# A graph network's update gate by seven block products, and the next x loaded later

## The chip, the cores and the metric

The kernel runs on one core of one Trainium2 chip. The metric is the device time of one execution in microseconds (us), the median of three runs.

## The reference

For 8 graphs of 1024 nodes and 256 features, three steps of a gated network, then a residual and a layer norm. Both aggregations use the same matrix, so its two halves of each weight can be added first.

```python
h = x
for _ in range(3):
    a_in = jnp.einsum('nm,bmd->bnd', adj, h)
    a_out = a_in
    av = jnp.concatenate([a_in, a_out], axis=-1)
    z = sigmoid(_lin(av, w3_w, w3_b) + _lin(h, u3_w, u3_b))
    r = sigmoid(_lin(av, w4_w, w4_b) + _lin(h, u3_w, u3_b))
    hv = tanh(_lin(av, w5_w, w5_b) + _lin(r * h, u5_w, u5_b))
    h = (1.0 - z) * h + z * hv
x = _layernorm(x + h, axis=-1)
```

## The kernel before

**Numbers.** Every float32 operand is a high part of TensorE's float32r type and a low part, so each product of two 128-blocks and 512 columns is three matmuls (high by high, low by high, high by low). `_hi` copies are made on ScalarE (ACT), `_lo` differences on VectorE (DVE).

**Turns.** The graphs go in four pairs, and a pair takes six turns, `pos` 0 to 5: each graph has three steps, and the pair's two graphs alternate. `turns` writes the order out by hand on each engine; semaphores alone join them. `pos` 0 is the last step of the pair before's odd graph, `pos` 5 that of the even one: there the kernel also adds x (`residual`), takes `statistics` and `variances` on DVE, and POOL (GpSimd) scales the rows and stores them. In those two turns DVE also turns the next x by blocks (`blocks_of_next_x`: four stream transposes from `x_in` to `x_res`), and SP sends the blocks with 16 small transfers to `hT` (`exchange_to_features`). Once they have landed, SP loads the x of the residual to `x_res` (`load_x_res`), as the blocks no longer need it.

**A turn on TensorE (PE).** First 84 matmuls: the aggregate of h for the next step, by seven block products instead of eight (products P1 to P7, of Strassen's kind, in the order P1, P2, P6, P5, P7, P3, P4). Their results end as four quarters C of the aggregate. The matrix's quarters A11 and A22 (2 MB each, high and low) take turns in one home, `STREAM`, and are reloaded each turn (`saved`). Then the gates. The quarter of outputs for chunk c of nodes and half a of features has a PSUM bank: RY, RW, RZ, RX for the gate r and then z, VY, VW, VZ, VX for the candidate.

**Split turns.** In the 16 turns with `pos` 1 to 4 (`splits`), the products of C with w4 (gate r) and w5 (candidate) are also made by seven products instead of eight. `quarter` issues one of them (three matmuls). Its operands are blocks of the weights or their sums (`weight_sums`, which lies over `x_in`), and C or its sums D, which DVE makes (`D_whole`) and splits (`D_lo`), in the home of the matrix's fourth sum, S4, which is reloaded behind. Since a product goes into two or more outputs, ACT copies partial results aside (`s_kept`, the order in `KEPT`) and DVE adds them (`s_whole`, order in `WHOLE`). The update gate z needs w3: its bank holds r's sum, to which `do_Z` adds the product with `dz` = w3 - w4 after r is read. `do_Z` takes all eight products, 12 matmuls for each chunk. `V_from_h` adds the candidate's product with r*h (`rh`, `rh_hi`, `rh_lo`), 12 matmuls for each chunk.

**DVE in the second half of `pos` 5**, in this order: `sums_of_nodes`, `rh(0)`, `late_node_lo`, `rh(1)`, `residual`, `statistics`, `variances`, `rh_lo(0)`, `rh_lo(1)`, `update`. `V_from_h(c)` on PE waits for `rh_lo(c)`.

## Time and profile before

| | us |
|---|---|
| median of 3 runs | 1129.8 (1129.06 to 1130.62) |
| the profiled execution, its own time | 1129.4 |
| its span in the trace | 1127.6 |
| PE busy in it | 1112.2 |
| DVE busy | 898.9 |
| ACT busy | 608.7 |
| POOL busy | 74.2 |

The span is what the trace covers, from the first to the last record; the time of the execution is 1.8 us longer. PE's granted clock is 0.996 of full speed over the span. A matmul's record lasts 389 ns, but the next one starts before it ends; the distance of their starts is what counts.

### The profile page before, as it was taken

What the parts mean: (1) busy time and instruction counts of PE and PEld (TensorE: products, weight loads), DVE (VectorE), ACT (ScalarE), POOL (GpSimd) and SP (SyncE); (2) the same over time, 40 slices, a digit from 0 to 9 for tenths busy, and PEclk for the clock granted to TensorE, in tenths of its full rate; (3) what the DMA queues carried; (4) which work ended last, traced back from release to release, by engine and by line L of the source; (5) the groups of instructions that cost most, each with busy time, mean ns of one, the idle gap of its engine ahead of it and who ended that gap; (6) DMA issues with size and microseconds to landing.
All of it is one profiled execution on the core that took longest, in us unless ns stands there. A gap on an engine that the chain in (4) does not pass through costs nothing.

```text
span 1127.6 us, 14323 instructions
## 1 busy us (share of the span) xinstructions
PE 1112.2 (99%) x5049; PEld 924.9 (82%) x5049; DVE 898.9 (80%) x1228; ACT 608.7 (54%) x1003; POOL 74.2 (7%) x100
## 2 busy tenths in 40 slices
PE   9999999999999999999999999999999999999995
PEld 8987888888888888888888888888888888888884
DVE  6998877878878778788786877887877878778776
ACT  6656465564444655655444556466444464655632
POOL 1000000000303000000032000000030300000004
PEclk9999999999999999999999999999999999999998
DMA  9574644656666456466654764643757556446642
GB/s 302 202 258 146 202 144 128 187 186 182 236 179 218 147 160 187 149 187 208 203 171 137 254 187 149 188 159 114 237 167 230 210 180 196 145 119 191 183 148 75
DMA packets 113532, 204.42 MB, mean 181 GB/s; under 512 B 9894, under 2 KB 27824, under 8 KB 112816
## 3 DMA queue, kind: packets, MB, share of 16 engines
q1 hardware_dynamic: 111120, 195.86, 55.4%
q0 software_dynamic: 2064, 7.35, 1.6%
q8 instruction: 40, 0.66, 0.2%
q14 instruction: 36, 0.29, 0.1%
q10 hardware_dynamic: 272, 0.26, 0.1%
HBM read 155.19 MB, written 15.73 MB: 152 GB/s over the span
## 4 chain that ended last, share of the span: by engine, by line
PE 93%; DVE 5%; ACT 1%; DMA 1%; issue 0%; SPq 0%; POOLq 0%; POOL 0%; DVEq 0%
PE slot L586 37%; PE slot L576 21%; PE slot L602 13%; PE slot L774 11%; PE slot L616 8%; PE slot L641 2%; DVE node_tiles L1199 1%; DMA h_nodes<-in_adj_dram 1%; DVE adj_ops L1199 0%; DVE adj_sums L1199 0%; PE slot L657 0%; DVE agg L1199 0%; ACT adj_ops L879 0%; DVE held L1205 0%; DVE x_in L1202 0%
## 5 line engine op out<-in xcount | busy, mean ns | idle before, releaser
L586 PE MATMUL slot<-adj_ops,node_tiles 128*128 128x512 f32 x1380 | 320.8, 389 | 0.2 <-issue 0.2
L586 PEld LDWEIGHTS slot<-adj_ops,node_tiles 128*128 128x128 f32 x1380 | 258.9, 188 | 54.7 <-issue 0.6
L586 PE MATMUL slot<-adj_sums,node_tiles 128*128 128x512 f32 x552 | 128.9, 389 | 0.0
L576 PE MATMUL slot<-agg,dzT_hi 128*128 128x512 f32 x384 | 126.0, 389 | 0.0
L586 PEld LDWEIGHTS slot<-adj_sums,node_tiles 128*128 128x128 f32 x552 | 103.6, 188 | 21.5
L774 PE MATMUL slot<-agg,u5T_hi 128*128 128x512 f32 x368 | 117.0, 389 | 0.0
L879 ACT ACTIVATE held<-slot 128x512 f32<-128x512 f32 x69 | 41.3, 599 | 95.1 <-PE slot L586 92.4
L972 ACT ACTIVATE rbuf<-slot,bias 128x512 f32<-128x512 f32 x96 | 61.1, 686 | 56.6 <-PE slot L774 50.0
L1205 DVE TENSOR_TENSOR rbuf<-rbuf,hT 128x1024 f32<-128x1024 f32 (+1 forms) x48 | 57.1, 1189 | 37.6 <-ACT rbuf L972 37.6
L616 PE MATMUL slot<-node_tiles,u3T_hi 128*128 128x512 f32 x256 | 86.7, 389 | 0.1
L576 PEld LDWEIGHTS slot<-agg,dzT_hi 128*128 128x128 f32 x384 | 72.1, 188 | 15.0
L774 PEld LDWEIGHTS slot<-agg,u5T_hi 128*128 128x128 f32 x368 | 69.1, 188 | 14.3
L879 ACT ACTIVATE node_tiles<-held 128x512 fp32r<-128x512 f32 x92 | 55.5, 632 | 46.4 <-PE slot L586 36.8
L1499 DVE TENSOR_TENSOR rbuf<-rbuf,hT 128x1024 f32<-128x1024 f32 x48 | 58.4, 1217 | 25.4 <-ACT rbuf L951 25.4
L602 PE MATMUL slot<-adj_ops,weight_sums 128*128 128x512 f32 x288 | 78.4, 389 | 0.2 <-DVE adj_ops L1199 0.2
L540 POOL TENSOR_TENSOR rstd<-var_eps,minus_half 128x8 f32<-128x8 f32 (+1 forms) x8 | 13.9, 1735 | 976.9 <-DVE var_eps L1366 976.9
L879 ACT ACTIVATE node_tiles<-hT 128x1024 fp32r<-128x1024 f32 x48 | 50.8, 1058 | 46.9 <-PE slot L586 42.0
L576 PE MATMUL slot<-agg,dzT_lo 128*128 128x512 f32 x192 | 74.7, 389 | 0.0
L774 PE MATMUL slot<-agg,u5T_lo 128*128 128x512 f32 x184 | 71.6, 389 | 0.0
L958 ACT ACTIVATE slot<-slot,bias 128x512 f32<-128x512 f32 x96 | 58.8, 649 | 19.8 <-PE slot L576 19.8
L879 ACT ACTIVATE agg<-rbuf 128x512 fp32r<-128x512 f32 x92 | 53.1, 624 | 30.1 <-PE slot L576 29.3
L1199 DVE TENSOR_TENSOR agg<-rbuf,agg 128x512 fp32r<-128x512 f32 x92 | 59.2, 685 | 8.0 <-ACT agg L879 8.0
(162 smaller groups left out, 2004.4 us busy)
## 6 DMA issues: line engine op xcount, KB each, us to landing
adj_ops<-saved_A SPq DMA_DIRECT2D x45, 2048.0 KB, 10.0
adj_ops<-saved_S SPq DMA_DIRECT2D x16, 2048.0 KB, 8.7
h_nodes<-rbuf SPq DMA_DIRECT2D x368, 64.0 KB, 5.7
x_in<-in_x_dram SPq DMA_DIRECT2D x7, 1024.0 KB, 11.7
hT<-x_res SPq DMA_DIRECT2D x112, 64.0 KB, 2.0
x_res<-in_x_dram SPq DMA_DIRECT2D x7, 1024.0 KB, 5.7
out_dram<-x_res POOLq DMA_DIRECT2D x7, 1024.0 KB, 11.4
saved_A<-adj_ops SPq DMA_DIRECT2D x2, 2048.0 KB, 14.8
```

Of the source, the lines that this page charges most:

```text
L576: last = nc.tensor.matmul(ps[:, a, :], s, m, start=opens and n == 0, stop=closes and n == len(todo) - 1, skip_group_check=continues)
L586: last = nc.tensor.matmul(ps, node[:, low, cols], mov[:, k, :], start=not adds and k == n == 0, stop=k == KC - 1 and n == 2, skip_group_ch ...
L602: last = nc.tensor.matmul(ps, stationary(low), moving_[mov], start=opens and n == 0, stop=n == 2, skip_group_check=True)
L616: last = nc.tensor.matmul(ps, w_["u3"][:, k, a * P:(a + 1) * P], moving(c, low)[:, k, :], start=opens and k == n == 0, stop=k == DT - 1 an ...
L641: last = nc.tensor.matmul(cols(slot[c][:, a, :]), node[:, s], cols(mov[:, m]), start=(k == 0 and n == 0), stop=(k == KT - 1 and n == 2))
L774: last_ = nc.tensor.matmul(ps[:, a, :], s["u5"][:, k, a * P:(a + 1) * P], agg[:, c, low, k, :], start=False, stop=k == DT - 1 and n == 2, ...
L879: return nc.scalar.activation(dst, src, ACT.Copy)
L958: gate = nc.scalar.activation(slot[2 + c][:, a, :], slot[2 + c][:, a, :], ACT.Sigmoid, bias=bias[:, 0, a:a + 1])
L972: return nc.scalar.activation(gates(c)[:, a, :], slot[c][:, a, :], ACT.Tanh, bias=bias[:, 2, a:a + 1])
L1199: return nc.vector.tensor_tensor(dst, src, hi.bitcast(F32), ALU.subtract)
L1205: return nc.vector.tensor_tensor(dst, one, other, ALU.subtract)
L1499: nc.vector.tensor_tensor(like_h(gates(c)), like_h(gates(c)), chunk(i, c), ALU.mult).then_inc(s_rh, 1)
```

## The change

- **Gate z.** In split turns z's 24 matmuls with `dz` become seven quarters, 21 matmuls, put between those of w4 and w5. The sums of `dz`'s blocks are made once, on POOL (`sums_of_dz`), in the first split turn, into `dz_sums`, which lies over `x_res`; they are saved, and POOL reloads them after each odd graph's store.
- **Partial results.** ACT copies four more of them aside in a split turn, three of them into `x_res` (`kept_Z1`, `kept_Z5`, `kept_Z6`), and DVE makes six more additions. The chunk-quarter C of (0, 1) is no longer split in these turns (one copy of ACT and one difference of DVE fewer).
- **S4** is reloaded by two transfers, its high half after V's last quarter and its low half after z's sums.
- **The next x** for `pos` 5 is no longer loaded at the end of `pos` 4, but in `pos` 5 behind A22's reload, and DVE turns its blocks behind C's low parts. `rh_lo(0)` now comes ahead of `residual` there.

```diff
-DONE = ("R1", "V1", "R5", "R6", "V5", "V6")
-KEPT = ("R1", "R5", "V1", "R6", "V5", "R7", "V6", "V7")
-WHOLE = ("RY", "RW", "VY", "VW")
+DONE = ("R1", "Z1", "R5", "R2", "R6", "Z5", "Z6", "V5", "Z7", "V1", "V6", "V2")
+KEPT = ("R1", "Z1", "R5", "r10", "R6", "Z5", "Z6", "V5", "r00", "R7", "Z7", "V1", "V6", "V7")
+WHOLE = ("Z11", "RY", "RW", "Z5", "VY", "VW", "Z0", "Z1")
...
+        kept_Z1 = kept_Z5 = dz_part[2]
+        kept_Z6 = dz_part[3]
...
+                if pos == POS - 1 and not last:
+                    load_x_in(2 * p + 2)
...
                 if not prepare:
                     sp.wait_ge(s_res_free, n + 1)
+                    sp.wait_ge(s_whole, nth_whole(4 * p + POS - 2, "Z1"))
                     load_x_res(n)
...
                     sp.wait_ge(s_Va, nth(g, 1))
-                    sp.wait_ge(s_whole, nth_whole(4 * p + pos, "VW"))
-                    sp.dma_start(whole_home(S4), saved_S4).then_inc(s_S4, DMA)
-                if pos == POS - 2 and not last:
-                    load_x_in(2 * p + 2)
+                    sp.dma_start(home(S4, 0).bitcast(F32), saved_S4[:, 0]).then_inc(s_S4, DMA)
+                    sp.wait_ge(s_whole, nth_whole(4 * p + pos, "Z1"))
...
+                    if n % 2:
+                        pool.dma_start(both_dz, saved_dz).then_inc(s_dz_in, DMA)
                     nc.gpsimd.memset(large_home[:], 0.0).then_inc(s_res_free, 1)
...
+            def sums_of_dz():
+                pool.wait_ge(s_prep, 2 * EXCHANGE)
+                pool.wait_ge(s_D_lo, 2)
+                whole, total = dz_part[3], dz_part[1]
+                nc.gpsimd.tensor_tensor(whole, w_hi["dz"][:].rearrange("p a o -> p (a o)").bitcast(F32),
+                                        w_lo["dz"][:].rearrange("p a o -> p (a o)").bitcast(F32), ALU.add
+                                        ).then_inc(s_dz, 1)
+                blocks = whole.rearrange("p (a o) -> p a o", a=DT)
+                A11, A12, A21, A22 = (blocks[:, it, ot * P:(ot + 1) * P] for ot in range(DT) for it in (1, 0))
+                S1_w, S2_w, S3_w, S4_w = (total[:, i * P:(i + 1) * P] for i in range(4))
+                pool.wait_ge(s_dz, 1)
+                nc.gpsimd.tensor_tensor(S1_w, A21, A22, ALU.add).then_inc(s_dz, 1)
+                nc.gpsimd.tensor_tensor(S3_w, A11, A21, ALU.subtract).then_inc(s_dz, 1)
+                pool.wait_ge(s_dz, 3)
+                nc.gpsimd.tensor_tensor(S2_w, S1_w, A11, ALU.subtract).then_inc(s_dz, 1)
+                pool.wait_ge(s_dz, 4)
+                nc.gpsimd.tensor_tensor(S4_w, A12, S2_w, ALU.subtract).then_inc(s_dz, 1)
+                pool.wait_ge(s_dz, 5)
+                nc.gpsimd.tensor_scalar(dz_sums[0], total, 1.0, None, ALU.mult).then_inc(s_dz, 1)
+                pool.wait_ge(s_dz, 6)
+                nc.gpsimd.tensor_tensor(dz_sums[1], total, dz_sums[0].bitcast(F32), ALU.subtract).then_inc(s_dz, 1)
+                pool.wait_ge(s_dz, 7)
+                pool.dma_start(saved_dz, both_dz).then_inc(s_dz_saved, DMA)
+                pool.wait_ge(s_dz_saved, DMA)
...
-                    quarter(VX, "w5", 1, C_parts(1, 1)).then_inc(s_split, 1)
+                    quarter(VX, "dz", 1, C_parts(1, 1)).then_inc(s_split, 1)
...
+                    pe.wait_ge(s_dz, 7)
+                    if p:
+                        pe.wait_ge(s_dz_in, DMA * p)
+                    quarter(VZ, "dz", 5, D_parts(1)).then_inc(s_split, 1)
+                    pe.wait_ge(s_kept, nth_kept(k, "Z1"))
+                    quarter(VX, "dz", 6, D_parts(2), opens=False).then_inc(s_split, 1)
                     pe.wait_ge(s_D, 4 * k)
                     quarter(VY, "w5", 5, D_parts(1)).then_inc(s_split, 1)
-                    pe.wait_ge(s_kept, nth_kept(k, "V1"))
-                    quarter(VZ, "w5", 2, C_parts(1, 0), opens=False)
                     pe.wait_ge(s_kept, nth_kept(k, "R6"))
                     pe.wait_ge(s_D_lo, nth_D(k, 3))
                     quarter(RX, "w4", 7, D_parts(3), opens=False).then_inc(s_R, 1)
+                    pe.wait_ge(s_kept, nth_kept(k, "Z6"))
+                    quarter(VX, "dz", 7, D_parts(3), opens=False).then_inc(s_split, 1)
                     pe.wait_ge(s_kept, nth_kept(k, "V5"))
                     quarter(VY, "w5", 3, C_parts(0, 0), opens=False)
-                    quarter(VX, "w5", 6, D_parts(2), opens=False).then_inc(s_split, 1)
+                    pe.wait_ge(s_kept, nth_kept(k, "r00"))
+                    quarter(RY, "dz", 3, C_parts(0, 0), opens=False).then_inc(s_Z, 1)
                     pe.wait_ge(s_kept, nth_kept(k, "R7"))
                     S_block(RX, 1, 1, False).then_inc(s_S, 1)
+                    pe.wait_ge(s_kept, nth_kept(k, "Z7"))
+                    quarter(VX, "w5", 1, C_parts(1, 1)).then_inc(s_split, 1)
                     pe.wait_ge(s_D_lo, nth_D(k, 4))
                     quarter(RX, "w4", 4, D_parts(4), opens=False).then_inc(s_R, 1)
+                    pe.wait_ge(s_whole, nth_whole(k, "Z11"))
+                    quarter(RZ, "dz", 2, C_parts(1, 0), opens=False)
+                    pe.wait_ge(s_kept, nth_kept(k, "V1"))
+                    quarter(VX, "w5", 6, D_parts(2), opens=False).then_inc(s_split, 1)
+                    quarter(VZ, "w5", 2, C_parts(1, 0), opens=False).then_inc(s_split, 1)
+                    pe.wait_ge(s_r, nth(g, 1))
+                    quarter(RX, "dz", 4, D_parts(4), opens=False).then_inc(s_Z, 1)
                     pe.wait_ge(s_kept, nth_kept(k, "V6"))
                     quarter(VX, "w5", 7, D_parts(3), opens=False).then_inc(s_Va, 1)
-                    do_Z(0)
+                    pe.wait_ge(s_whole, nth_whole(k, "VY"))
+                    pe.wait_ge(s_rh_lo, nth4(g, 0, 1))
+                    V_block(0, 0)
                     pe.wait_ge(s_kept, nth_kept(k, "V7"))
                     quarter(VX, "w5", 4, D_parts(4), opens=False).then_inc(s_Va, 1)
-                    do_Z(1)
-                    pe.wait_ge(s_whole, nth_whole(k, "VY"))
                     pe.wait_ge(s_whole, nth_whole(k, "VW"))
-                    V_from_h(0)
+                    V_block(0, 1).then_inc(s_V, 1)
                     V_from_h(1)
...
                     D_hi(1)
-                    C_hi(0, 1, Y)
                     act.wait_ge(s_P[4], g)
                     C_hi(1, 0, X)
                     act.wait_ge(s_split, nth_split(k, "R1"))
                     copy(RZ, RX).then_inc(s_kept, 1)
                     act.wait_ge(s_D, 4 * k - 2)
                     D_hi(2)
+                    act.wait_ge(s_res_free, n + 1)
+                    act.wait_ge(s_split, nth_split(k, "Z1"))
+                    copy(kept_Z1, VX).then_inc(s_kept, 1)
                     act.wait_ge(s_split, nth_split(k, "R5"))
                     copy(RW, RY).then_inc(s_kept, 1)
                     act.wait_ge(s_D, 4 * k)
                     D_hi(3)
                     D_hi(4)
-                    act.wait_ge(s_split, nth_split(k, "V1"))
-                    act.wait_ge(s_C_lo[0][1], g + 1)
-                    copy(VZ, VX).then_inc(s_kept, 1)
...
+                    act.wait_ge(s_split, nth_split(k, "R2"))
+                    r_of(1, 0).then_inc(s_kept, 1)
+                    T1_T2_hi()
                     act.wait_ge(s_split, nth_split(k, "R6"))
                     copy(kept_R6, RX).then_inc(s_kept, 1)
+                    act.wait_ge(s_split, nth_split(k, "Z5"))
+                    act.wait_ge(s_whole, nth_whole(k, "Z11"))
+                    copy(kept_Z5, VZ).then_inc(s_kept, 1)
+                    act.wait_ge(s_dz, 5)
+                    act.wait_ge(s_split, nth_split(k, "Z6"))
+                    copy(kept_Z6, VX).then_inc(s_kept, 1)
                     act.wait_ge(s_split, nth_split(k, "V5"))
                     copy(VW, VY).then_inc(s_kept, 1)
                     act.wait_ge(s_whole, nth_whole(k, "RY"))
-                    r_of(0, 0)
+                    r_of(0, 0).then_inc(s_kept, 1)
                     act.wait_ge(s_R, nth(g, 0))
                     copy(kept_R7, RX).then_inc(s_kept, 1)
+                    act.wait_ge(s_split, nth_split(k, "Z7"))
+                    copy(kept_Z7(), VX).then_inc(s_kept, 1)
+                    act.wait_ge(s_whole, nth_whole(k, "RW"))
+                    r_of(0, 1).then_inc(s_r, 1)
+                    act.wait_ge(s_split, nth_split(k, "V1"))
+                    copy(VZ, VX).then_inc(s_kept, 1)
+                    act.wait_ge(s_Z, nth(g, 0))
+                    act.wait_ge(s_rh, nth(g, 0))
+                    rh_hi_of(0)
+                    act.wait_ge(s_R, nth(g, 1))
+                    r_of(1, 1).then_inc(s_r, 1)
                     act.wait_ge(s_split, nth_split(k, "V6"))
                     copy(kept_V(0), VX).then_inc(s_kept, 1)
-                    act.wait_ge(s_whole, nth_whole(k, "RW"))
-                    r_of(0, 1).then_inc(s_r, 1)
-                    act.wait_ge(s_R, nth(g, 1))
-                    r_of(1, 0)
-                    r_of(1, 1).then_inc(s_r, 1)
                     act.wait_ge(s_Va, nth(g, 0))
                     copy(kept_V(1), VX).then_inc(s_kept, 1)
-                    T1_T2_hi()
-                    act.wait_ge(s_Z, nth(g, 0))
-                    rh_hi(0)
-                    z(0)
+                    act.wait_ge(s_rh, nth(g, 1))
+                    rh_hi_of(1)
                     B21_B22_hi()
-                    act.wait_ge(s_Z, nth(g, 1))
-                    rh_hi(1)
-                    z(1)
                     for c in range(CHUNKS):
                         act.wait_ge(s_V, nth(g, c))
                         for a in range(DT):
                             candidate(c, a).then_inc(s_cand, 1)
+                        act.wait_ge(s_whole, nth_whole(k, f"Z{c}"))
+                        z_of(c)
...
-                    if fresh and prepare:
+                    if fresh and prepare and pos == 0:
...
                     C_lo(1, 0, X)
+                    if fresh and prepare and pos:
+                        blocks_of_next_x()
...
-                    C_lo(0, 1, Y)
                     dve.wait_ge(s_D, 4 * k)
                     D_lo(3)
-                    D_lo(4)
                     sums_of_nodes()
                     node_operand_lo("B11", natural(0, 0, fresh))
+                    dve.wait_ge(s_kept, nth_kept(k, "r10"))
+                    add(RZ, RZ, kept_Z1).then_inc(s_whole, 1)
+                    node_operand_lo("T1", by_feature(held_1))
                     dve.wait_ge(s_kept, nth_kept(k, "R6"))
                     add(RY, RY, kept_R6).then_inc(s_whole, 1)
+                    node_operand_lo("T2", by_feature(held_2))
+                    D_lo(4)
                     dve.wait_ge(s_kept, nth_kept(k, "R7"))
                     add(RW, RW, kept_R7).then_inc(s_whole, 1)
+                    T3_sum()
+                    rh(0)
+                    dve.wait_ge(s_Z, nth(g, 0))
+                    add(RY, RY, kept_Z5)
+                    add(RW, RW, kept_Z5).then_inc(s_whole, 1)
+                    rh_lo(0)
                     dve.wait_ge(s_kept, nth_kept(k, "V6"))
                     add(VY, VY, kept_V(0)).then_inc(s_whole, 1)
-                    rh(0)
+                    rh(1)
                     dve.wait_ge(s_kept, nth_kept(k, "V7"))
                     add(VW, VW, kept_V(1)).then_inc(s_whole, 1)
-                    rh(1)
-                    node_operand_lo("T1", by_feature(held_1))
-                    node_operand_lo("T2", by_feature(held_2))
-                    T3_sum()
-                    rh_lo(0)
+                    rh_lo(1)
+                    dve.wait_ge(s_whole, nth_whole(k, "Z5"))
+                    add(RY, RY, kept_Z6)
+                    add(RW, RW, kept_Z7()).then_inc(s_whole, 1)
+                    dve.wait_ge(s_Z, nth(g, 1))
+                    add(RX, RX, kept_Z7()).then_inc(s_whole, 1)
                     node_operand_lo("B21", natural(1, 0, fresh))
                     node_operand_lo("B22", natural(1, 1, fresh))
-                    rh_lo(1)
...
                     late_node_lo()
                     rh(1)
+                    if pos == 0:
+                        residual(n)
+                    rh_lo(0)
                     if pos == POS - 1:
                         residual(n)
                         dve.wait_ge(s_res, nth(n, 1))
                         statistics(x_res, range(KT))
                         variances(n, range(KT), KT * n)
-                    if pos == 0:
-                        residual(n)
-                    rh_lo(0)
                     if pos == 0:
```

TensorE in a split turn, from the third weight quarter of w4 to the candidate's last product (`dz_sums` holds the sums of dz's blocks, `agg` is C, `adj_ops` here D). Before:

```order
L602 MATMUL slot<-adj_ops,weight_sums 128x512 x3
L576 MATMUL slot<-agg,dzT_hi 128x512
L576 MATMUL slot<-agg,dzT_lo 128x512
L576 MATMUL slot<-agg,dzT_hi 128x512 x2
L576 MATMUL slot<-agg,dzT_lo 128x512
...
L602 MATMUL slot<-adj_ops,w5T_hi 128x512
L602 MATMUL slot<-adj_ops,w5T_lo 128x512
L602 MATMUL slot<-adj_ops,w5T_hi 128x512
```

The same place now:

```order
L653 MATMUL slot<-agg,weight_sums 128x512 x3
L653 MATMUL slot<-adj_ops,weight_sums 128x512 x3
L653 MATMUL slot<-adj_ops,dz_sums 128x512 x6
L653 MATMUL slot<-adj_ops,weight_sums 128x512 x6
L653 MATMUL slot<-adj_ops,dz_sums 128x512 x3
L653 MATMUL slot<-agg,weight_sums 128x512 x3
L653 MATMUL slot<-agg,dz_sums 128x512 x3
```

The long runs of `dzT` are gone, and the first quarter with `dz_sums` stands 36 matmuls behind the first one of w4.

DVE in `pos` 5, from the last add of the aggregate to the small vectors of the variance (`x_res<-x_in` are the four block transposes, `agg<-rbuf,agg` is `rh_lo`). Before:

```order
L1220 STREAM_TRANSPOSE x_res<-x_in 128x512 x4
L1202 TENSOR_TENSOR slot<-held,slot 128x512
...
L1199 TENSOR_TENSOR agg<-slot,agg 128x512 x2
L1205 TENSOR_TENSOR held<-x_in 128x512
...
L1499 TENSOR_TENSOR rbuf<-rbuf,hT 128x1024
...
L1202 TENSOR_TENSOR x_res<-x_res,h_nodes 128x8x128 x2
```

And now:

```order
L1299 TENSOR_TENSOR slot<-held,slot 128x512
...
L1296 TENSOR_TENSOR agg<-slot,agg 128x512 x2
...
L1317 STREAM_TRANSPOSE x_res<-x_in 128x512 x4
L1302 TENSOR_TENSOR held<-x_in 128x512
...
L1599 TENSOR_TENSOR rbuf<-rbuf,hT 128x1024
...
L1296 TENSOR_TENSOR agg<-rbuf,agg 128x512
...
L1299 TENSOR_TENSOR x_res<-x_res,h_nodes 128x8x128 x2
```

The transposes stand behind four more rows, right ahead of the node sums, and the first `rh_lo` stands ahead of the residual's two additions.

## Rows read from the trace of the kernel before

**Rows 1.** The page, part 1: busy time and share by engine, over the whole span.

```profile
PE 1112.2 (99%) x5049; PEld 924.9 (82%) x5049; DVE 898.9 (80%) x1228; ACT 608.7 (54%) x1003; POOL 74.2 (7%) x100
```

**Rows 2.** Waits of PE: who was waited for, us in total, times, longest.

```profile
PE slot L866 <- DVE h_nodes L1202: 3.2, 2, 2.6
...
PE slot L602 <- DVE adj_ops L1199: 0.2, 1, 0.2
```

**Rows 3.** Engines in a stretch of about a turn: busy us, instructions, clock, DMA.

```profile
160.00:205.00 45.00, 45.00 (x200) 37.24 (x200) 35.94 (x47) 26.46 (x45) 0.00 (x0) 1.00 0.52 164
```

**Rows 4.** The chain that ended last, one split turn: start us, us, what.

```profile
159.98 19.04 PE slot L586 x84
...
204.86 19.04 PE slot L586 x84
```

**Rows 5.** Timeline of ACT, the same split turn.

```profile
187.22 0.60 ACT L879 ACTIVATE rbuf<-slot 128x512 f32<-128x512 f32 x1 [2.72 <-PE slot L602]
...
191.11 0.68 ACT L1110 ACTIVATE rbuf<-slot,bias 128x512 f32<-128x512 f32 x1
...
196.06 1.15 ACT L879 ACTIVATE agg<-rbuf 128x512 fp32r<-128x512 f32 x2 [0.60 <-PE slot L576]
```

**Rows 6.** Timeline of DVE, the last turn of the second pair.

```profile
536.52 2.48 DVE L1220 STREAM_TRANSPOSE x_res<-x_in 128x512 f32<-128x512 f32 x4
...
542.59 0.68 DVE L1205 TENSOR_TENSOR held<-x_in 128x512 f32<-128x512 f32 x1
...
555.27 2.36 DVE L1202 TENSOR_TENSOR x_res<-x_res,h_nodes 128x1024 f32<-128x1024 f32 x2 [0.51 <-DMA x_res<-in_x_dram]
...
561.36 1.30 DVE L1199 TENSOR_TENSOR agg<-rbuf,agg 128x512 fp32r<-128x512 f32 x2
```

**Rows 7.** Timeline of SP, the same turn.

```profile
549.47 0.38 SPq L424 DMA_DIRECT2D x_res<-in_x_dram  x1
```

**Rows 8.** The chain: the start of the turn behind two last turns.

```profile
295.98 16.32 PE slot L586 x72
...
568.51 19.04 PE slot L586 x84
```

**Rows 9.** DVE: the first pair's residual, and the second pair's transposes one turn later.

```profile
283.30 2.36 DVE L1202 TENSOR_TENSOR x_res<-x_res,h_nodes 128x1024 f32<-128x1024 f32 x2 [1.08 <-DMA x_res<-in_x_dram]
...
582.75 2.48 DVE L1220 STREAM_TRANSPOSE x_res<-x_in 128x512 f32<-128x512 f32 x4
```

**Rows 10.** All waits: DVE for the residual's x: us in total, times, longest.

```profile
DVE x_res L1202 <- DMA x_res<-in_x_dram: 5.6, 6, 1.6
```

**Rows 11.** DVE in the first split turn.

```profile
89.13 0.69 DVE L1199 TENSOR_TENSOR adj_ops<-adj_whole,adj_ops 128x512 fp32r<-128x512 f32 x1
...
92.67 0.68 DVE L1199 TENSOR_TENSOR adj_ops<-adj_whole,adj_ops 128x512 fp32r<-128x512 f32 x1
```

**Rows 12.** PE in the same turn.

```profile
89.97 0.93 PE L602 MATMUL slot<-adj_ops,weight_sums 128*128 128x512 f32 x3 [0.16 <-DVE adj_ops L1199]
...
96.58 1.52 PE L602 MATMUL slot<-adj_ops,weight_sums 128*128 128x512 f32 x6
```

**Rows 13.** POOL by shape: busy us, mean ns.

```profile
L549 POOL TENSOR_SCALAR x_res<-x_res,rstd,shift 128x256 f32<-128x256 f32 x56 | 44.6, 812 | 0.8
...
L543 POOL TENSOR_TENSOR shift<-minus_mean,rstd 128x4 f32<-128x4 f32 x1 | 0.2, 203 | 0.1
```

**Rows 14.** Timeline of POOL: the second pair's store after its last turn.

```profile
571.68 0.96 POOL L553 DMA_DIRECT2D out_dram<-x_res  x1 [0.30 <-POOL x_res L549]
581.89 0.15 POOL L556 MEMSET large_home<- 128x72 f32 x1 [9.25 <-DMA out_dram<-x_res]
```

**Rows 15.** Timeline of POOL: the memset behind the first pair's odd store.

```profile
360.07 0.15 POOL L556 MEMSET large_home<- 128x72 f32 x1 [10.73 <-DMA out_dram<-x_res]
```

**Rows 16.** The last store, alone on the queues: us to landing.

```profile
DMA to landing us min/median/max: 5.1/5.1/5.1
```

**Rows 17.** Timeline of PE, first turn of the second pair.

```profile
312.55 3.00 PE L586 MATMUL slot<-adj_ops,node_tiles 128*128 128x512 f32 x12 [0.24 <-issue]
```

More of the change, by code:

```diff
@@ L128, in gnn_program @@
         x_in = sb("x_in", [P, KT, D])
+        with nc.sbuf_tensor("dz_sums", [P, KT, D], F32R) as dz_sums_in:
+            pass
         x_res = sb("x_res", [P, KT, D])
@@ L469, in turn @@
                     sp.dma_start(whole_home(STREAM), saved[1]).then_inc(s_A22, DMA)
+                if pos == POS - 1 and not last:
+                    load_x_in(2 * p + 2)
+                if pos == POS - 1 and last:
+                    for c in range(CHUNKS):
+                        for h in range(2):
+                            sp.dma_start(last_tiles(c, h), last_rows(x, c, h)).then_inc(s_xin, DMA)
                 if pos == 1:
@@ L500, in turn @@
                     sp.wait_ge(s_Va, nth(g, 1))
[L501 to L508 removed]
+                    sp.dma_start(home(S4, 0).bitcast(F32), saved_S4[:, 0]).then_inc(s_S4, DMA)
+                    sp.wait_ge(s_whole, nth_whole(4 * p + pos, "Z1"))
+                    sp.dma_start(home(S4, 1).bitcast(F32), saved_S4[:, 1]).then_inc(s_S4, DMA)
                 if pos == POS - 1 and not last:
@@ L598, in stationary @@
                         return (w_hi[w], w_lo[w])[low][:, a, o * P:(o + 1) * P]
-                    return sums_of(weight_sums_in[:], w, low)[:, total[m] * P:(total[m] + 1) * P]
+                    cols = slice(total[m] * P, (total[m] + 1) * P)
+                    return dz_sums[low][:, cols] if w == "dz" else sums_of(weight_sums_in[:], w, low)[:, cols]
                 for n, (low, mov) in enumerate(((0, 0), (1, 0), (0, 1))):
@@ L733, in block_products @@
                     pe.wait_ge(s_op_lo["B22"], g)
-                    pe.wait_ge(s_S4, DMA * (1 + 4 * p + max(pos - 1, 0)))
+                    pe.wait_ge(s_S4, DMA * (1 + 2 * (4 * p + max(pos - 1, 0))))
                     block_product(Y, "B22", home(S4, 0), home(S4, 1), adds=True).then_inc(s_P[3], 1)
```

40 lines of the change are left out of this document (32 added, 8 removed).

## The prediction

> **What bounds the kernel now.** I read the page's busy times first: PE is busy for 1112.2 us of the span of 1127.6 us, DVE for 898.9 [rows 1]. PE's own waits come next: the longest in total is 3.2 us, at the very end, and a wait for DVE's D comes to 0.2 us [rows 2]. The stretch of one split turn shows PE busy for all of 45 us at full clock, beside 35.9 us of DVE and 26.5 us of ACT [rows 3]. The chain that ended last is PE from turn to turn: a split turn lasts 204.86 - 159.98 = 44.88 us [rows 4]. The code gives it 84 matmuls for the aggregate and 114 for the gates, 198, so one costs 44.88/198 = 0.2267 us. Each matmul less is a gain of that, and each wait that reaches PE is a loss in full; other engines count only through such waits.
>
> **1. The matmuls.** A split turn drops three, and there are 16 of them: 48 x 0.2267 = **10.9 us less**.
>
> **2. The copies and additions in split turns.** I count from the start of the turn's first weight quarter, in matmuls of 0.2267 us. DVE gets six additions more and one difference less, 5 x about 0.7 = 3.5 us, so some 39.4 us of a turn of 44.2; ACT gets four copies more and one less, 3 x 0.6 = 1.8 us, some 28.3. Both stay below PE, so order decides. The tightest place is z's fourth quarter, matmul 78 (17.68 us): it needs r of chunk 1 whole. ACT gets there by a chain that starts when w5's first quarter ends, a record's tail behind matmul 66, at about 15.16: the copy of V1 (0.60 us alone, some 0.50 to the next start [rows 5]), two copies of r*h (1.15 us for both, about 1.06 to the next start by the last row there), and r's sigmoid (0.68, the middle row). 15.16 + 0.50 + 1.06 + 0.69 = 17.41, and with 0.15 us from the end of a DVE result to PE's start (a D that ended at 89.13 + 0.69 = 89.82 let PE start at 89.97 [rows 11, 12]) 17.56. That is 0.12 us ahead. By the same count the partial results of V6 and V7 and of VY and VW come 0.3 to 0.4 us ahead. I take **0**; if ACT is 0.2 us slower there, it is 16 x 0.1 to 0.2, at most 3 us. The end of DVE's list moves some 0.7 us into the next turn, which DVE's wait for P7 there covers. The half of C that is no longer split comes off DVE and ACT, which is no gain by itself.
>
> **3. The sums of dz, once.** POOL starts them when D's second low part is done in the first split turn: 92.67 + 0.68 = 93.35 [rows 11]. PE wants them 36 matmuls into the weight part. The row of six matmuls at 96.58 stands at matmul 33 [rows 12], so that is 96.58 + 3 x 0.2267 = 97.26. In these 3.9 us POOL has seven instructions in a chain: three of 512 columns and four of 128, two of which run one behind the other without a wait. The nearest row is its scaling of 256 columns, 812 ns beside a busy DVE [rows 13]. By columns: 3 x 1.62 + 4 x 0.41 = 6.5, and 0.1 us for each of the waits, 7.2 us. It ends at 100.6, so PE waits **3.4 us**, once. From below: the four small ones at 0.20 us, as the multiplication of four columns [rows 13], and the large ones at two thirds of the row's time a column, 3 x 1.1, with gaps some 4.4 us: a wait of 0.5. From above: two inputs at twice the one-input time and four small ones at 0.81: 3 x 3.25 + 4 x 0.81 = 13 us, a wait of 9.1. I stay near the row, as its operation also reads scalars and DVE is as busy.
>
> The Trainium skill (GPSIMD Engine Reference, section 3.1) gives 4497 ns for a two-input addition of 2048 float32 columns; by its rate the 512-wide ones are an estimated 1.1 us each and the wait would be about 1 us instead of 3.4. The same page's specifications say that POOL shares its SBUF interface with DVE, and this speaks for the slower rate beside a busy DVE. No row of before has this operation.
>
> **4. The next x, in three last turns.** Here I expect the change to give its gain back. Before, the block transposes start at 536.52; now they stand where the node sums began, at 542.59 [rows 6], because C's low parts wait for PE's last product. That is 6.07 us later. Everything behind it is a chain without slack: the 16 block transfers, their landing, the load of the residual's x, issued at 549.47 [rows 7], and DVE's residual, which at 555.27 started on that load's landing (0.51 us of waiting [rows 6]). The residual waited so six times [rows 10]. So it starts at 561.34. Residual, statistics and variances take 561.36 - 555.27 = 6.09 us [rows 6], and `rh_lo(1)` still stands behind them: it starts at 567.43, and its first half ends (0.69 us later, half of the pair's 1.30 and a tail) at 568.12. PE can go on at 568.27. It wants to at the start of the last 12 matmuls, 568.51 - 0.16 - 2.72 = 565.63 (the chain's times are 0.16 us behind the matmul's start) [rows 8]. **PE waits 2.6 us.** The same in the first pair: the residual at 283.30 + 6.07, and 6.94 more = 296.31, against 295.98 - 2.88 = 293.10, 3.2 us [rows 8, 9]. For the third pair I take the second's. Together **8.4 us**. `rh_lo(0)`, moved ahead, is in time. Bounds: 7.5 (the first pair's transfers, one of which was slow, go as in the second) to 9.5 (the load of x delays h's exchange as well). In the fourth pair the next x isn't prepared: 0.
>
> **5. What POOL does with it.** The variance is 6.1 us late, so POOL's store starts later: 571.68 + 6.1 = 577.8 in the second pair, 6.8 us into the next turn, which itself starts 2.6 us late. DVE's transposes in that turn wait for the store. It took 581.89 - 571.68 = 10.2 us beside A22's reload and h's exchange [rows 14], but 5.1 us alone [rows 16]. At 10.2 us the transposes start at 581.89 + 6.1 + 0.2 = 588.2, 17.1 us into a turn that starts at 571.1, where they now start 14.2 us into theirs (582.75 [rows 9]). C's low part that PE wants next ends 5.4 us behind their start (541.9, one difference ahead of 542.59, against 536.52 [rows 6]), at 22.5, and PE wants it after 96 matmuls, at 21.8: with 0.15 to pass it on a loss of 0.9 us. In the first pair the turn waits longer, so some 1.5 to 2: in all three up to 3.8. As A22's reload is half done when the store now starts, I take 8 us and **0** for PE, with 3.8 as the upper end.
>
> The Trainium skill (DMA: Bandwidth & Descriptors, Queues, rings and completion order) says that each DMA engine goes round between the queues that have work: POOL's store then has half the rate while A22 lasts, and nearly all later. By this the price is the 0 that I take; by an unchanged store it is 3.8.
>
> **6. A small gain.** In the first pair's next turn PE waited for A22: 312.55 - (295.98 + 16.32) = 0.25, and 12 matmuls took 3.00 instead of 2.72 [rows 8, 17], 0.5 us. As the store now comes later, **0.5 less**. POOL's reload of dz's sums, half a store's bytes, is issued where the memset stood, at 360.07 in the first pair [rows 15]; PE wants it 36 matmuls into a weight part that starts at 295.98 + 0.5 + (204 + 84) x 0.2267 = 361.8, so at 369.9. The 9.8 us between them cover it, as twice its bytes took 10.2 in company [rows 14]; what it exceeds them by would be lost three times.
>
> **The sum.** -10.9 + 0 + 3.4 + 8.4 + 0 - 0.5 = +0.4 us. Against the profiled execution's own 1129.4 us (1.8 beside its span) that is 1129.8. The median of before is 0.4 higher, so in its terms 1130.2, and I say **1130**.
>
> **The rivals.**
> - *The sums on POOL take long.* Every two-input instruction at twice the row: 13 us, so a wait of 9.1. 1130.2 + 5.7 = 1135.9, slower. It decides for slower from a chain of 9.3 us on, when PE waits 5.5 us and the sum passes +2.3. For it: POOL was never measured here on two wide inputs, and DVE is at it all the time. Against: the row already has DVE beside it.
> - *The store does not get shorter*, +3.8: 1134.0. For it: 10.2 us beside other transfers [rows 14]. Against: 5.1 us alone [rows 16].
> - *ACT's chain to z's fourth quarter is late in every split turn*, by 0.2 us: +3.2, 1133.4. For it: 0.12 us of slack. Against: all its links are from rows of the same turn.
> - *POOL is quick*: a wait of 0.5 for 3.4, 1127.3, faster.
> - *The last turns don't wait*, because x's load lands much sooner than I shift it, or the transposes find an earlier place: 1130.2 - 8.4 = 1121.8. Against it: the residual waited for its load's landing in all six turns that have one [rows 10].
>
> **How the numbers follow.** My forecast 0.40; long POOL sums 0.14; a long store 0.13; late ACT 0.08; quick POOL 0.15; no wait in the last turns 0.10. A measurement of this kernel tells no change from 0.2%, 2.3 us, so from 1127.5 to 1132.1. Faster: 0.15 + 0.10 = 0.25. Slower: 0.14 + 0.13 + 0.08 = 0.35. Same: 0.40. Range: from 1125.5, below quick POOL, leaving out the case without waits, to 1136, the top of long POOL sums; the likeliest case's own is 1128 to 1132.
>
> **What the profile after would show.** (1) 21 matmuls fewer than 24 in z and turns of 44.2 us for `pos` 1 to 4 without waits of PE; wrong if PE waits for ACT's r there. (2) One wait of PE for POOL's sums before the first quarter with `dz_sums`, 3.4 us. (3) In three turns a wait of PE for `rh_lo` just ahead of the last 12 matmuls, 2.5 to 3.2 us, with DVE before it at residual and statistics. (4) `large_home`'s memset no later than 15.5 us into the next turn, and no wait of PE for C's low parts. The forecast falls if (3) isn't there, or if (2) is above 6 us.

## The result: 9.6 us slower, outside the range

| | before | after |
|---|---|---|
| median of 4 runs, one chip, us | 1129.62 (1129.06 to 1130.62) | 1139.20 (1137.59 to 1139.91) |
| profiled execution's span | 1127.6 | 1138.1 |
| PE's granted clock over the span | 0.996 | 0.989 |

The ratio is 1.0082, interval 1.0069 to 1.0095: slower by 0.7 to 1.0%. The forecast was 1130, the range up to 1136.

**The profile after.** The page's busy times answer to [rows 1]:

```profile
PE 1109.5 (97%) x5001; PEld 921.4 (81%) x5001; DVE 951.7 (84%) x1308; ACT 629.5 (55%) x1051; POOL 81.5 (7%) x111
```

There are 48 matmuls fewer, but PE is busy only 2.7 us less (1112.2 to 1109.5), where 10.9 were expected. So it is not waits alone: some matmuls got slower. PE's waits (who was waited for, us in total, times, longest) answer to [rows 2]:

```profile
PE slot L825 <- DVE agg L1296: 7.9, 3, 3.2
PE slot L942 <- DVE h_nodes L1299: 4.7, 2, 4.1
PE slot L653 <- POOL dz_sums L602: 4.3, 1, 4.3
```

L825 is `V_from_h` waiting for `rh_lo(1)`, three times; L653 is the first quarter with `dz_sums`, once. The chain of the first pair's `pos` 5 shows how the first comes about:

```profile
253.82 19.05 PE slot L636 x84
...
274.13 1.31 DVE x_res L1317 x2
...
285.96 2.01 DMA hT<-x_res
...
288.13 5.45 DMA x_res<-in_x_dram
...
293.69 0.11 DVE x_res L1299
...
296.43 2.38 DVE stats L1444 x7
...
299.78 0.70 DVE agg L1296
...
300.53 4.62 PE slot L825 x12
305.15 0.93 PE slot L636 x4
```

Late transposes, 16 transfers, the residual's x, residual, statistics, `rh_lo(1)`, PE: link by link as forecast. But the turn takes 305.15 - 253.82 = 51.33 us, 5.1 over the 46.24 of before (249.74 to 295.98 there), and the wait is 3.2. The last rows say why: 12 matmuls took 4.62 us, not 2.72. PE by microsecond (columns: length of the stretch, busy us with the matmuls started, granted clock, DMA share, GB/s):

```profile
300.00:301.00 1.00, 0.47 (x2) 1.00 1.06 338
301.00:302.00 1.00, 1.00 (x5) 0.57 0.17 51
302.00:303.00 1.00, 1.00 (x4) 0.50 0.00 0
303.00:304.00 1.00, 1.00 (x3) 0.50 0.00 0
304.00:305.00 1.00, 1.00 (x5) 0.73 0.00 0
305.00:306.00 1.00, 1.00 (x6) 1.00 0.00 0
```

After the wait PE was granted 0.50, its 1.2 GHz level, and then 1.00, 2.4 GHz, again. That cost 4.62 - 2.72 = 1.9 us. All four waits were followed by such a stretch; the kernel before has none between its start and its end. The one for POOL, from the chain of the first split turn:

```profile
102.31 6.67 PE slot L653 x21
108.98 1.36 PE slot L667 x6
110.34 1.81 PE slot L653 x8
```

21 matmuls in 6.67 us, where 21 x 0.2267 = 4.76: 1.9 again.

**The account of the spans:** fewer matmuls -10.9; POOL's sums 4.3 + 1.9; the three `pos` 5 turns 5.09 + 4.24 + 4.05 = 13.4, of which 7.9 are waits and 5.5 half clock (1.9, 1.9 and 1.7); the last turn to the end 63.0 for 61.3, +1.7; the gap at A22 -0.5; the start of the kernel about +0.5. Sum +10.4, measured 1138.1 - 1127.6 = 10.5.

### The profile page after: what moved, and what is told of

Its sections match the earlier page's. It is cut to its first block, busy times and chain, and to the rows that moved or that the text cites. A ratio compares the mean times of both kernels' runs of the same rounds, so it can differ in the third digit from the quotient of the medians.

```text
span 1138.1 us, 14504 instructions
## 1 busy us (share of the span) xinstructions
PE 1109.5 (97%) x5001; PEld 921.4 (81%) x5001; DVE 951.7 (84%) x1308; ACT 629.5 (55%) x1051; POOL 81.5 (7%) x111
## 4 chain that ended last, share of the span: by engine, by line
PE 81%; DVE 9%; SPq 4%; DMA 2%; issue 1%; POOL 1%; ACT 1%; DVEq 0%; POOLq 0%
PE slot L636 35%; PE slot L653 20%; PE slot L667 7%; PE slot L825 6%; PE slot L626 6%; PE slot L903 4%; SPq L460 2%; PE slot L692 2%; DMA x_res<-in_x_dram 1%; SPq L451 1%; DVE stats L1444 1%; DVE node_tiles L1296 1%; DVE adj_ops L1296 1%; DVE agg L1296 1%; DVE x_res L1299 1%
## 5 line engine op out<-in xcount | busy, mean ns | idle before, releaser
L825 PE MATMUL slot<-agg,u5T_hi 128*128 128x512 f32 x240 | 82.0, 406 | 7.9 <-DVE agg L1296 7.9
L653 PE MATMUL slot<-adj_ops,weight_sums 128*128 128x512 f32 x288 | 79.4, 394 | 0.2 <-DVE adj_ops L1296 0.2
L1296 DVE TENSOR_TENSOR node_tiles<-held,node_tiles 128x512 fp32r<-128x512 f32 x92 | 63.4, 696 | 3.8 <-ACT node_tiles L955 3.8
L653 PEld LDWEIGHTS slot<-adj_ops,weight_sums 128*128 128x128 f32 x288 | 54.9, 191 | 12.0 <-issue 0.6
L955 ACT ACTIVATE adj_ops<-adj_whole 128x512 fp32r<-128x512 f32 x64 | 38.6, 626 | 46.9 <-DVE adj_whole L1302 46.9
L825 PEld LDWEIGHTS slot<-agg,u5T_hi 128*128 128x128 f32 x240 | 47.2, 197 | 19.2 <-DVE agg L1296 9.1
L1323 DVE STREAM_TRANSPOSE rbuf<-hT 128x1024 f32<-128x1024 f32 x46 | 57.2, 1243 | 5.5 <-issue 3.4
L1396 DVE TENSOR_TENSOR rbuf<-rbuf,slot 128x1024 f32<-128x1024 f32 x46 | 56.2, 1222 | 4.8
## 6 DMA issues: line engine op xcount, KB each, us to landing
out_dram<-x_res POOLq DMA_DIRECT2D x7, 1024.0 KB, 11.3
```

The source lines that it names most:

```text
L653: last = nc.tensor.matmul(ps, stationary(low), moving_[mov], start=opens and n == 0, stop=n == 2, skip_group_check=True)
L825: last_ = nc.tensor.matmul(ps[:, a, :], s["u5"][:, k, a * P:(a + 1) * P], agg[:, c, low, k, :], start=False, stop=k == DT - 1 and n == 2, ...
L955: return nc.scalar.activation(dst, src, ACT.Copy)
L1296: return nc.vector.tensor_tensor(dst, src, hi.bitcast(F32), ALU.subtract)
L1323: nc.vector.transpose(by_blocks(gates(c).rearrange("p r n -> p (r n)")), by_blocks(hT[i][:, 2 * c:2 * c + 2, :, :].rearrange("p r a n -> p ...
L1396: nc.vector.tensor_tensor(gates(c), gates(c), slot[2 + c][:], ALU.mult).then_inc(s_step, 1)
```

## The experiments

The theory after the result (A): the late x makes PE wait in three turns, POOL's sums once, and each such wait is followed by matmuls at half clock. The rivals: the half clock, or some of the time, belongs to the new z itself; or only the waits belong to x. "Before" is run beside each; its medians lay between 1129.45 and 1130.11.

**1. x early again.** The changed kernel with the load of x back at the end of `pos` 4, behind S4's low half, and its transposes back ahead of C's low parts.

```diff
-                if pos == POS - 1 and not last:
+                if pos == POS - 2 and not last:
                     load_x_in(2 * p + 2)
...
-                    if fresh and prepare and pos == 0:
+                    if fresh and prepare:
                         blocks_of_next_x()
...
-                    if fresh and prepare and pos:
-                        blocks_of_next_x()
```

> The changed kernel with the next x loaded and transposed where the kernel before does it (the four last tiles stay late). Theory A (the late x makes PE wait in three turns, and PE then runs about 3.4 us at half clock, 1.9 us more each time): the three turns of `pos` 5 go from 51.33, 50.48 and 50.29 us back to 46.24, their half clock and their waits are gone, 13.4 us less, about 1125.7. Rival B (only the waits are owed to x; the half clock has another cause in the new z): the waits go, 7.9 us, and the half clock stays, about 1131. Rival C (the early x meets the new order of S4's reload and costs split turns something): above 1128 with turns over 44.2 us.

Measured 1130.71 (1129.13 to 1132.54), ratio to before 1.0009, interval 1.0000 to 1.0018; span 1127.3. So 8.5 us come back by medians, 10.8 by spans, and not 13.4. The median alone is rival B's number, but the trace isn't B's: no matmul behind the three waits ran at a clock under 1.00, and the twelve took 3.04 us. The turns of `pos` 5 are 47.20 (523.99 to 571.19), for 46.24 expected. PE still waits there:

```profile
PE slot L653 <- POOL dz_sums L602: 4.3, 1, 4.3
PE slot L825 <- DVE agg L1296: 1.9, 3, 0.6
```

DVE's part of the chain tells what for:

```profile
288.74 0.64 ACT agg L955
...
289.41 0.05 DVE agg L1296
...
290.62 2.37 DVE x_res L1299 x2
```

The residual (L1299) starts when `rh_lo(0)` is done, and that waits for ACT's r*h, which waits for PE. The change put `rh_lo(0)` ahead of `residual`. All split turns behind the first stay at 44.20, so rival C falls.

**2. x late, in the kernel before.** Only the moves of x (the load and the last tiles behind A22's reload, the transposes behind `C_lo(1, 0, X)`, `rh_lo(0)` ahead of `residual`), z still by eight products.

```diff
-                if pos == POS - 2 and not last:
+                if pos == POS - 1 and not last:
                     load_x_in(2 * p + 2)
...
+                    if fresh and prepare and pos:
+                        blocks_of_next_x()
...
+                    rh_lo(0)
...
                         residual(n)
```

> The kernel before with the late x alone: load, last tiles and transposes where the change has them, z still by eight products. Theory A: three waits of 2.3 to 3.2 us, each followed by half clock, +13.4; the last turn +1.6 for the tiles; -0.5 at A22: about 1144. Rival B (half clock comes from the new z): +7.9 and the rest, about 1138.6. Rival D (the x in itself costs nothing, only beside the new z): about 1130.

Measured 1143.01 (1142.03 to 1144.24), 1.0120, interval 1.0105 to 1.0136: 13.1 over before. The chain shows all three at half clock, without any of the new z:

```profile
295.59 4.59 PE slot L774 x12
...
572.43 4.53 PE slot L774 x12
...
848.28 4.61 PE slot L774 x12
```

The waits are 7.3 us in total (2.4, 2.9 and 2.0). This settles it against rivals B and D.

**3. POOL's sums at once.**

```diff
                 pool.wait_ge(s_prep, 2 * EXCHANGE)
-                pool.wait_ge(s_D_lo, 2)
```

> The changed kernel, with POOL's sums of dz's blocks started as soon as the first features have landed, and not behind D's second low part. Theory A: PE's wait of 4.3 us in the first split turn and the half clock behind it (21 matmuls in 6.67 us for 4.76) go, 6.2 us less, about 1133. Rival B (the half clock at that place comes with the new quarters themselves, not with the wait): 4.3 us less, about 1135. Rival E (POOL's sums, moved beside other DVE work, slow that down): under 3 us less.

Measured 1137.96 (1134.46 to 1138.47), 1.0070, interval 1.0057 to 1.0084: only 1.2 us under the changed kernel. PE's wait for POOL's sums is gone, but the first turn's DVE, on which all hangs there, got longer. DVE's differences of 128x128 in the changed kernel, 63 to 69 us (busy us, mean ns):

```profile
L1302 DVE TENSOR_TENSOR h_nodes<-h_nodes 128x128 f32<-128x128 f32 x6 | 1.7, 290 | 0.1
```

and here, with POOL's chain beside them (62.75 to 70.65 us):

```profile
L1301 DVE TENSOR_TENSOR h_nodes<-h_nodes 128x128 f32<-128x128 f32 x6 | 3.3, 546 | 0.1
```

C's third quarter ends the chain 3.6 us later than in the changed kernel (86.99 for 83.36), 0.3 of which are the start's. So 6.2 came off and 3.3 went on: rival E. The Trainium skill (GPSIMD Engine Reference, Specifications) says that POOL's SBUF interfaces are shared with VectorE and contend with DVE's instructions that have two SBUF inputs; this trace agrees, 546 ns for 290.

The profiled execution, 1134.46, was the fastest, and shows that half clock isn't sure to follow a wait. The waits of the second and third pair are both 2.3 us:

```profile
570.18 3.04 PE slot L824 x12
...
842.08 4.61 PE slot L824 x12
```

**4. `rh_lo(1)` ahead of the statistics**, x still late.

```diff
                         residual(n)
+                        rh_lo(1)
                         dve.wait_ge(s_res, nth(n, 1))
                         statistics(x_res, range(KT))
                         variances(n, range(KT), KT * n)
...
-                    rh_lo(1)
```

> The changed kernel with late x as it is, but in `pos` 5 the low part of chunk 1's r*h stands ahead of the statistics of the rows instead of behind the variances. It comes 4.2 us earlier, and PE wanted it 2.3 to 3.2 us earlier, so the waits go, though x is as late as before. Theory A: 13.4 us less, and what the later variances give back by POOL's store, 0 to 2: about 1126 to 1128. Rival B (half clock has another cause): about 1131. Rival F (x's transfers themselves disturb PE's operands): the turns stay above 48 us.

Measured 1140.23 (1138.11 to 1142.51), 1.0093, interval 1.0079 to 1.0107: nothing gained, where 11 to 13 were expected. This miss is mine, and it teaches most. The waits left `pos` 5, whose turns are 46.24 again though x's transfers ran as late as in the changed kernel, so rival F falls. But waits stand one turn later, at C's last low parts (L626):

```profile
PE slot L626 <- DVE agg L1296: 8.4, 3, 3.3
```

The chain of that turn:

```profile
304.21 6.84 POOL x_res L570 x8
...
311.34 3.11 DMA out_dram<-x_res
...
318.62 0.16 DVE x_res L1317
...
322.82 1.21 DVE agg L1296 x2
...
324.16 20.84 PE slot L626 x84
```

PE no longer waits in `pos` 5, so the turn behind starts 46.24 us after that turn's start and not 51.33, but the next transposes start only 2.0 us earlier (318.62 for 320.58). The two turns take 350.44 - 253.41 = 97.03 us; in the changed kernel 351.43 - 253.82 = 97.61; in experiment 5 below, with x early, 92.5. The lateness is a debt of the chain through `x_res`, whichever wait pays it. Term 5 of the prediction was zero only because PE had already waited. One of these three waits, the second pair's 3.3 us, wasn't followed by half clock; the other two, of 2.6 and 2.4 us, were.

**5. x early, and `residual` ahead of `rh_lo(0)`** as in the kernel before.

```diff
-                    if pos == 0:
-                        residual(n)
+                    residual(n)
                     rh_lo(0)
                     if pos == POS - 1:
-                        residual(n)
```

> The changed kernel with x early as in the first experiment, and in `pos` 5 DVE's residual ahead of `rh_lo(0)` again, where the kernel before has it (behind it, the residual waits for ACT's r*h and so for PE). Theory A: the wait of 0.6 us and the 0.3 us of slower matmuls that each of the three turns kept there go: turns of 46.24 us, 2.9 us less than with x early alone, about 1127.8. Rival G (the order of the residual is indifferent, the 0.6 us come from the new z): turns stay at 47.2, about 1130.7.

Measured 1128.12 (1126.46 to 1129.82), 0.9984, interval 0.9975 to 0.9993: 2.6 under experiment 1, for 2.9 expected, and rival G falls. All turns of `pos` 5 are 46.24 (254.31 to 300.55), no wait of PE is left in them.

**6. And the last tiles early.** They go back to the end of `pos` 4, behind `load_x_in`.

```diff
-                if pos == POS - 1 and last:
+                if pos == POS - 2 and last:
                     for c in range(CHUNKS):
                         for h in range(2):
                             sp.dma_start(last_tiles(c, h), last_rows(x, c, h)).then_inc(s_xin, DMA)
```

> The kernel of e5_order with the four last tiles of x loaded at the end of `pos` 4 as before the change. Theory A: in the last turn SP no longer issues them ahead of h's exchange; the last turn to the end is 61.3 us again instead of 63.0: 1.6 us less, about 1126.2. Rival H (the last turn's end does not hang on SP's issues): equal to e5_order. Then what is left of the change is the z by seven products, with its wait for POOL's sums.

Measured 1125.98 (1125.67 to 1126.56), 0.9965, interval 0.9952 to 0.9979. DVE's wait in the last turn, for h's exchange, in the changed kernel:

```profile
DVE x_res L1299 <- DMA h_nodes<-rbuf: 6.3, 1, 6.3
```

and here:

```profile
DVE x_res L1299 <- DMA h_nodes<-rbuf: 3.3, 1, 3.3
```

The last turn to the end is 61.7, against 62.9 in experiment 5, and the median is 2.1 us lower. But the last turn isn't the same in each trace: it took 61.5 and 61.6 in experiments 2 and 9 with the tiles late, and 62.6 and 62.1 in experiments 10 and 11 with them early. What does part the traces is that wait for the exchange: 5.0 to 7.1 us in all nine with the tiles late, 3.3 to 4.3 in the three versions of the changed kernel with them early. How much of it reaches the end isn't shown beyond the pair of medians.

Of the change only the new z, with its reload of S4 by two transfers, is left in this kernel, and it is 4.1 us faster than before: 10.9 for the matmuls, less 4.3 for the wait for POOL's sums and 2.6 for the 21 matmuls behind it. They took 7.37 us there and not 6.67: the granted clock was 0.50 already while PE still waited (101 to 102 us), where in the changed kernel it fell after PE had started again.

**7 and 8. Waits made on purpose.** On the kernel of experiment 5, `BN_STATS` without use ahead of `rh_lo(1)`; they read r*h and write to a tile of their own.

```diff
                         variances(n, range(KT), KT * n)
+                        for j in range(12):
+                            nc.vector.bn_stats(pause[:, j, :], gates(1)[:, 0, 0:D])
```

> The kernel of e5_order with 12 BN_STATS without use (about 0.34 us each, 4.1 us) on DVE ahead of `rh_lo(1)` in the three turns of `pos` 5, behind the variances, so that POOL's store isn't late. Slack there is about 2.8 to 3.4 us, so PE waits 0.7 to 1.3 us, three times. If a wait costs its length alone: 2 to 4 us over e5_order. If each also costs half clock for a stretch (1.9 us): 8 to 10. If only long waits do: 2 to 4 here, and the larger price in the next run.

> As e8_pause12 with 17 BN_STATS (5.8 us): PE waits 2.4 to 3.0 us three times, as in the changed kernel, but with x early. If a wait costs its length alone: 7 to 9 us over e5_order. If each is followed by half clock: 13 to 15 us, as the change itself lost there. Were the half clock owed to x's transfers, it would be missing here.

With 12, 1138.71 (1137.16 to 1139.18), 10.6 over experiment 5; with 17, 1145.52 (1143.24 to 1146.22), 17.4 over it. The 12 took 4.0 us together, as I had planned, but PE's slack there was 1.6 to 1.9 us (the 4.0 less the waits) and not the 2.8 to 3.4 that I had put, so the waits came out longer. With 12:

```profile
PE slot L826 <- DVE agg L1297: 6.7, 3, 2.4
```

and in the chain

```profile
299.42 4.48 PE slot L826 x12
...
572.75 4.62 PE slot L826 x12
...
846.12 4.61 PE slot L826 x12
```

6.7 us of waits and 5.6 too long in the twelves (3 x 2.72 = 8.2 would be full clock) make 12.3; the spans differ by 11.9. With 17 the waits are 11.3 and the twelves take 4.59, 5.38 and 5.49, 7.3 too long: 18.6, the spans differ by 19.4. x is early in both. So a stalled PE is enough, whatever stalled it.

**9. A shorter wait**, with 9 of them.

> The kernel of e5_order with 9 BN_STATS ahead of `rh_lo(1)`. By e8_pause12 (waits of 2.2 us with 12) the waits are 1.0 us each, three times. If a wait of this length leaves the clock alone, as 0.6 us did with x early: 3 to 3.5 us over e5_order. If the clock falls as behind 2.2 us: about 8.5.

Measured 1129.51 (1128.72 to 1131.54), ratio 1.0003, interval 0.9994 to 1.0012: 1.4 over experiment 5 by medians, 2.1 over it when each is set against the before run beside it. Waits and matmuls:

```profile
PE slot L826 <- DVE agg L1297: 3.5, 3, 1.2
```

```profile
297.74 3.02 PE slot L826 x12
...
568.50 3.02 PE slot L826 x12
...
839.24 3.02 PE slot L826 x12
```

No half clock in these three turns; behind the wait for POOL's sums it is there as before. The three turns take 47.70 each, together 4.4 us longer: 3.5 of waits, 0.9 in the matmuls right behind them. That the whole kernel shows only 1.4 to 2.1, the spans 1.9, isn't settled: in the profiled pair the start and the first split turn are 1.2 us shorter here than in experiment 5, and the last turn 1.3; whether the medians differ for the same reason isn't shown.

**10 and 11. POOL's sums earlier, but not at once**, on the kernel of experiment 6. The one waits as follows, the other, by `pool.wait_ge(s_C12, 1)`, for C's third quarter.

```diff
-                pool.wait_ge(s_D_lo, 2)
+                pool.wait_ge(s_D_lo, 1)
```

> The kernel of e6_tiles, with POOL's sums of dz started behind D's first low part (about 90.1) instead of the second (93.7). If POOL's chain keeps its 8.2 us and DVE its pace, it ends at 98.4 and PE waits 0.6 us instead of 4.3, and the half clock behind the wait goes too: 3.7 + 2.6 = 6.3 us less, about 1119.7. If POOL and DVE hold each other up there as in e3_dz_early (where DVE's path came 3.6 us later), D's parts come later and PE waits for them instead: 2 to 4 us less, about 1123.

> As e7_dz1, but POOL starts when C's third quarter is summed (about 88.1). By POOL's own time it is ready at 96.3, before PE wants it: the whole wait of 4.3 us and the half clock go, 7 us under e6_tiles, about 1119. If DVE, which is then on the path that PE waits for, is held up beside POOL by more than what this saves, it is no faster than e7_dz1, and the profile shows D's differences above 0.70 us and a wait of PE for D.

Behind D's first low part: 1121.54 (1120.42 to 1123.56), 0.9932, interval 0.9918 to 0.9945; POOL's chain took 9.0 us and not 8.2, so a wait of 1.6 us is left and not 0.6, with no half clock behind it; the time lies between the two that I had named. Behind C's third quarter: **1119.85** (1119.51 to 1123.73), 0.9923, interval 0.9910 to 0.9937. PE's waits there name POOL's sums no more:

```profile
PE slot L942 <- DVE h_nodes L1299: 3.6, 2, 2.9
PE slot L700 <- POOL ident L551: 1.5, 1, 1.5
PE slot L708 <- DMA h_nodes<-in_adj_dram: 1.0, 2, 0.7
PE slot L667 <- DVE node_tiles L1296: 0.4, 1, 0.4
```

The last is the price: one DVE difference of 1024 columns took 1.48 us for 1.22 beside POOL. I had expected 1119. This version is faster than both kernels, 9.6 us under before, and holds all of the new z.

## Why the prediction was wrong

1. **The matmuls, -10.9: right.** Fifteen of the 16 split turns are 44.20 us to the hundredth; the first has the wait for POOL's sums. That this is a gain when nothing else moves, experiments 6 and 11 show.
2. **Copies and additions, 0: right.** No wait of PE for ACT's r or DVE's additions in any split turn, though the slack had been put at 0.12 us.
3. **POOL's sums: the wait is 4.3 for 3.4.** The chain took 8.2 us, 94.08 to 102.25, for 7.2. The large instructions were near my 1.62 (1.76, 1.51, 1.26), the small ones not by columns at all:

```profile
L586 POOL TENSOR_TENSOR x_res<-dzT_hi,dzT_lo 128x512 f32<-128x512 f32 x1 | 1.8, 1757 | 89.4 <-DVE adj_ops L1296 89.4
L600 POOL TENSOR_SCALAR dz_sums<-x_res 128x512 fp32r<-128x512 f32 x1 | 1.5, 1513 | 0.1
L602 POOL TENSOR_TENSOR dz_sums<-x_res,dz_sums 128x512 fp32r<-128x512 f32 x1 | 1.3, 1264 | 0.1
L594 POOL TENSOR_TENSOR x_res<-x_res 128x128 f32<-128x128 f32 x1 | 0.9, 910 | 0.0
```

   These are 0.8 to 0.9 us for 128 columns, where I had 0.41. The estimate from the Trainium skill (GPSIMD Engine Reference, section 3.1), a wait of about 1 us, was further off; beside a busy DVE the row was the better guide.
4. **The next x, 8.4 us of waits: mechanism and size right, price wrong.** The waits are 7.9 (3.2, 2.3, 2.3 for 3.2, 2.6, 2.6), but the three turns lost 13.4.
5. **POOL's store, 0: the number right, the reason wrong, so in part luck.** I let the store shrink to 8 us. It took 11.2 us in the first pair (309.14 to 320.34), 11.4 and 10.8 in the others. It also started only 4.0 us into the next turn and not 6.7, beside more of A22's reload than I had put there. What I made of the queues' taking turns, half the rate at first and nearly all later, did not come out in this kernel; the store of experiment 4, which started 11.7 us into the turn, took 7.0 us. The turns behind are still 46.28, 46.26 and 46.27. The half clock, which the forecast lacked, had let each of them begin 1.7 to 1.9 us later, and that gave the store room. Experiment 3 has the same wait without it in its first pair: store 10.6 us, the turn behind 46.70, so a loss of 0.5. In its second pair, with 10.0 us, the turn is 46.25. So the rival's 3.8 for an unchanged store would have been too much as well. Experiment 4 shows how little room there was.
6. **The gap at A22, -0.5: right.**

**The failed step** is in the first part: "each wait that reaches PE is a loss in full". It is a loss of more. Each of the four waits brought matmuls at half clock, 1.7 to 1.9 us apiece, 7.4 us together, a term that the sum did not have; experiments 2, 7 and 8 show it with the causes apart. With it, +0.9 of term 3 and +1.7 for the last turn, the forecast's +0.4 becomes +10; without it the time would have stayed inside the range. The signs that I had named for the profile, a wait for POOL's sums under 6 us and three waits for `rh_lo`, were all there: none of them looked at the clock. The last turn was the other omission: the sum has no term for the four last tiles' transfers, but SP issues them ahead of h's exchange, on whose landing DVE's residual then waited 6.3 us.

The Trainium skill (TensorE: Matmul & The Clock Gate, What's actually happening) says that PE's clock follows how busy PE has been. By it a kernel with PE busy throughout holds 2.4 GHz, and a stall puts that at risk; the rows agree: 0.50 behind the waits of 2.3 to 4.3 us, 1.00 in the split turns without one. It is a risk and no certainty: in experiments 3 and 4 three waits of 2.3 to 3.3 us were followed by 1.00. I had priced a stall by its length alone.

## What to carry to other kernels

- Where PE is the bound, price a stall by its length and by what the clock may take behind it. Look at the chain for the same group of matmuls with two durations (2.72 and 4.62 us), and at the granted clock behind each wait.
- A late link in a chain through a shared buffer is a debt. Reordering the consumer moves the wait to the next user of the buffer; only making the link earlier pays it. The sum of two turns, not one, shows which it was.
- A one-time preparation on another engine wants a start between too early (it slows the engine on the path) and too late (it is waited for). Moving one semaphore here was worth some 5.5 to 6 us (experiment 11 against 6).

## What the runs showed of the hardware

- **Waits and clock, in these traces:** behind waits of 0.6, 1.2 and 1.6 us all matmuls ran at full clock. Of the 26 waits of 2.0 to 4.3 us, those at the start and the end of the kernels left out, 23 were followed by a stretch at half clock; experiment 3 has one of 3.1 and one of 2.3 us without it, and experiment 4 one of 3.3. What decides isn't shown. In experiment 3 the runs with a granted clock of 0.993 took 1134.46 and 1136.42 us, those with 0.990 to 0.991 took 1137.96 to 1138.47. But that isn't all of the spread: experiment 11, whose trace has no half clock before the end, also has runs from 1119.51 to 1123.73 at 0.994 to 0.995, where before stays within 1.9.
- **POOL's two-input instructions beside a busy DVE don't go by columns:** 128 columns took 0.46 to 1.44 us, 512 columns 1.26 to 2.17, and how much of that is waiting for DVE isn't shown. They slow DVE too: from 290 to 546 ns for 128x128.
- **SP's queue order costs time without moving a byte more:** with four transfers put ahead of an exchange, DVE waited 5.0 to 7.1 us for its landing and not 3.3 to 4.3, and moving them back made the median 2.1 us lower (experiments 5 and 6: 1126.46 to 1129.82 late, 1125.67 to 1126.56 early).
